# First attention pass: five of the eight one-hot blocks of the last eight sets made on GpSimd

## The edit

In the last eight sets (96 to 103), five of the eight one-hot blocks are made by GpSimd, after it has issued all of its gathers, and three by VectorE. GpSimd waits for the sums of set s-2 before it writes set s, as VectorE does. A new semaphore, `mp_done`, tells TensorE that the five blocks are there. Lines that start with # name where a part stands.

```diff
-            LAG, RG = 8, 12
+            LAG, RG, PM = 8, 12, 5
...
 # GpSimd block, after the loop that issues all gathers
+                    for s in range(SETS - LAG, SETS):
+                        pool.wait_ge(sum_done, 4 * (s - 1))
+                        for k in range(PM):
+                            ins = nc.gpsimd.tensor_scalar(M[s % 2][:, k * P:(k + 1) * P], iota_row[:],
+                                                          drel[:, 8 * s + k:8 * s + k + 1], None, ALU.is_equal)
+                        ins.then_inc(mp_done, 1)
...
 # VectorE, weigh(s)
                         if s >= 2:
                             dve.wait_ge(sum_done, 4 * (s - 1))
-                        for k in range(8):
+                        for k in range(PM if s >= SETS - LAG else 0, 8):
                             ins = dve.tensor_scalar(M[s % 2][:, k * P:(k + 1) * P], iota_row[:],
                                                     drel[:, 8 * s + k:8 * s + k + 1], None, ALU.is_equal)
                         ins.then_inc(m_done, 1)
...
 # TensorE, sums(s, half)
+                        if s >= SETS - LAG:
+                            pe.wait_ge(mp_done, s - (SETS - LAG) + 1)
                         for u in range(2 * half, 2 * half + 2):
                             ss = 4 * s + u
```

More of the change, by code:

```diff
@@ L625, in stage_gat @@
              fx_done, pq_ready, t3_done, p_done, d_done, t4_done, ex_done, scale_done, m_done, y_done, sum_done,
-             add_done, copy_done, s_row) = (sem("f_" + x) for x in (
+             add_done, copy_done, mp_done, s_row) = (sem("f_" + x) for x in (
                  "mt", "ab", "mm", "rd", "e", "t1", "x", "mask", "f", "t2", "r", "dr", "fx", "pr", "t3", "p", "d", "t4",
-                 "ex", "sc", "m", "y", "sum", "add", "cp", "row"))
+                 "ex", "sc", "m", "y", "sum", "add", "cp", "mp", "row"))
             rows = drel_rows.rearrange("j e -> (j e)").unsqueeze(0)
```

## The program it belongs to

```python
xl = (x @ W).reshape(N, 8, 16)
e = leaky_relu(a_src[src] + a_dst[dst], 0.2)
ex = exp(e - segment_max(e, dst)[dst])
out = segment_sum(alpha[:, :, None] * xl[src], dst)   # alpha = ex / segment_sum(ex, dst)[dst]
```

## Where the time went without the edit

| quantity | value |
|---|---|
| time, median of 3 runs | 7441.63 us (7435.65 to 7728.36) |
| the profiled execution's own time | 7464.53 us |
| span of the profiled execution | 7462.8 us |
| one-hot blocks of this pass, VectorE: count, median, first and last start | 832, 279 ns, 205.9 to 1487.2 us |
| gathers of this pass, GpSimd: count, busy, mean | 832, 864.4 us, 1039 ns |
| sums of this pass, TensorE: count, busy, mean | 1664, 420.4 us, 431 ns |
| last of the adds of this pass, start | 1492.23 us |

### Profiler output for the unedited kernel

The page is one execution under the profiler, slowest core; times in us unless marked ns, Lnnn a source line. Parts: engine busy times, 40 slices in busy tenths (PEclk is TensorE's granted clock), DMA queues, the critical chain, the costliest instruction groups (busy, mean ns, idle before and its releaser), DMA issues. The chain is left out here.

```text
span 7462.8 us, 73316 instructions
## 1 busy us (share of the span) xinstructions
PE 3700.3 (50%) x18984; PEld 3265.0 (44%) x18984; DVE 2617.7 (35%) x8721; ACT 1470.7 (20%) x3431; POOL 4020.3 (54%) x4127
## 2 busy tenths in 40 slices
PE   1555665643333330218888884555555563333335
PEld 1555555522322230117777773555555552222224
DVE  2454545542121120103333353555555553111113
ACT  1221221110000000003333333444444431000000
POOL 6566666336566650165666624555555524666662
PEclk6555555675655665657666676777778776555557
DMA  3333332231121110221211114434444421111111
GB/s 96 86 84 82 86 87 80 59 135 42 44 51 48 49 44 10 78 60 44 52 52 51 51 35 127 114 111 115 116 114 117 113 62 48 44 46 47 47 46 30
DMA packets 392257, 522.43 MB, mean 70 GB/s; under 512 B 105210, under 2 KB 275921, under 8 KB 391497
## 3 DMA queue, kind: packets, MB, share of 16 engines
q0 software_dynamic: 131200, 271.80, 14.7%
q1 hardware_dynamic: 257993, 245.82, 10.9%
q10 hardware_dynamic: 2689, 0.36, 0.0%
HBM read 473.64 MB, written 50.76 MB: 70 GB/s over the span
## 5 line engine op out<-in xcount | busy, mean ns | idle before, releaser
L1044 PE MATMUL PS<-arena,att 128*128 x3328 | 725.3, 349 | 1422.5 <-issue 1373.3
L1044 PEld LDWEIGHTS PS<-arena,att 128*128 128x128 f32 x3328 | 625.2, 257 | 1523.2 <-issue 1521.8
L1507 POOL DMA_INDIRECT arena<-tab_x,idx_a x880 | 833.7, 947 | 730.0 <-PE PS L1564 402.4
L678 POOL DMA_INDIRECT arena<-tab,idx_a x832 | 864.4, 1039 | 505.7 <-DVE att L840 254.2
L990 POOL DMA_INDIRECT arena<-tab_rel,idx_b x782 | 760.0, 972 | 598.1 <-issue 228.6
L491 POOL DMA_INDIRECT arena<-tab_rel,idx_b x782 | 743.6, 951 | 459.3 <-issue 213.1
L990 POOL DMA_INDIRECT arena<-tab_h,HT x782 | 750.0, 959 | 424.0 <-issue 232.3
L1564 PE MATMUL PS<-arena 128*128 128x129 f32 x1760 | 343.6, 354 | 669.2 <-ACT arena L1600 583.9
L1564 PEld LDWEIGHTS PS<-arena 128*128 128x128 f32 x1760 | 290.9, 250 | 725.0 <-ACT arena L1600 631.6
L583 DVE TENSOR_TENSOR arena<-arena,PS 128x128 f32 x832 | 239.8, 288 | 837.8 <-DMA arena<-tab_rel,idx_b 609.6
L1017 DVE TENSOR_SCALAR att<-iota_row,drel,wgt 128x128 f32<-128x128 f32 x832 | 219.8, 359 | 845.2 <-remote 791.9
(11 more groups left out here) (358 smaller groups left out, 5577.1 us busy)
## 6 DMA issues: line engine op xcount, KB each, us to landing
arena<-pair_d SPq DMA_DIRECT2D x220, 256.0 KB
arena<-tab_u SPq DMA_DIRECT2D x880, 64.0 KB
arena<-drel_rows SPq DMA_DIRECT2D x104, 512.0 KB
tab_rel<-arena SPq DMA_DIRECT2D x50, 512.0 KB
arena<-tab_rel,idx_b POOLq DMA_INDIRECT x1564
arena<-tab_x,idx_a POOLq DMA_INDIRECT x880
arena<-tab,idx_a POOLq DMA_INDIRECT x832
arena<-tab_h,HT POOLq DMA_INDIRECT x782
```

The lines of the kernel that those rows point to most:

```text
L678: pool.indirect_dma_start(out=G[:, o:o + 136], out_offset=None, in_=tab0, in_offset=bass.IndirectOffsetOnAxis(ap=idx_src[:, 8 * s + k:8 * ...
L1044: ins = nc.tensor.matmul(acc, M[s % RM][:, k * P:(k + 1) * P], G[:, bass.ds(e * (2 * D) + g * D, D)], start=False, stop=True, skip_group_c ...
L1507: pool.indirect_dma_start(out=G[:, o:o + D], out_offset=None, in_=tab_x, in_offset=bass.IndirectOffsetOnAxis(ap=idx_pair[:, 4 * g + u:4 * ...
```

## A guess before measuring

The prediction took VectorE to bound the last eight rounds of the first attention pass; 8.2 us saved less 1.5 us for waits and contention made 6.7 us, which it said gives 7435 us, range 7420 to 7450.

## On the chip

The kernel needs nearly the same time, 0.25% more.

| | before | after |
|---|---|---|
| time, median of 37 runs each | 7449.62 us | 7467.03 us |
| ratio after/before, 95% interval | | 1.0025 (1.0016 to 1.0034) |
| the profiled execution's own time | 7464.53 us | 7458.30 us |
| its span | 7462.8 us | 7456.5 us |

Single executions scatter widely: after from 7444.62 to 7487.22 us, before from 7426.39 to 7506.94 us. Three more of before, at 7601.66, 7728.36 and 8564.58 us, are disturbed (slow) executions and do not enter the ratio. So the two traces set side by side show the wrong sign, and a difference between two of their stages can be chance. The median of after is 17 us over that of before. The change was slower, not 7 us faster, and 7467 us lies outside the predicted range.

What follows compares the result with a forecast made beforehand.

Steps and rivals of the forecast that it cites:

- VectorE bounds this stretch; five of eight blocks fewer, 5/8 of 1.65 us in eight rounds, save 8.2 us, less 1.5 us for waits and contention: First attention pass, last eight rounds: VectorE saves 1.03 us a round, 8.2 us in all, 6.7 us after the deduction.
- The stage's end hangs on its last add: End of the first attention pass: VectorE's last add sets the stage's end, so all 8.2 us lie on VectorE's path.
- 284 to 457 ns a block: GpSimd's five blocks a round, estimated from two 128x128 forms it had run: 1.4 to 2.3 us, ready in time.
- VectorE and GpSimd hinder each other, 10 us: Last eight rounds, rival: on-chip memory contention stops VectorE for GpSimd's whole 2.3 us each round, 10 us more, 7452 us.

Runs made afterwards that it cites:

- the run meant to test it: Against the kernel before, one bare semaphore increment on GpSimd after every fourth gather of the second attention pass (220 in all): 7432.65 us against 7457.96 us, ratio 0.9969.

## Review

### Why the prediction was wrong

The main cause of the outcome: with tensor_scalar operations (the one-hot blocks) on GpSimd in the first attention pass, the kernel is slower outside the stretch they run in. The stretch itself became 3.7 us shorter, the whole 17 us longer, so some 20 us were lost elsewhere. This is shown by what was run. In the table, the second attention pass is a later pass over the edges, 3 ms on, for which GpSimd issues 880 gathers; the last column is the part of it that TensorE spent at the lower of its two granted clocks (1.2 and 2.4 GHz), from the clock records of the traces.

| first attention pass, last eight sets | ratio to before | gathers' issue, first / second attention pass | second attention pass | at the lower clock |
|---|---|---|---|---|
| the kernel before | 1 | 955 / 947 ns | 1571.9 us | 732 us |
| VectorE makes three blocks, nobody the other five | 0.9998 | 952 / 944 | 1571.5 | 739 |
| semaphore and waits only | 1.0002 | 952 / 944 | 1571.8 | 732 |
| 40 bare increments on GpSimd | 0.9997 | 952 / 944 | 1574.8 | 725 |
| 40 tensor_tensor products on GpSimd, otherwise the change | 0.9990 | 952 / 944 | 1569.1 | 747 |
| as before, but 220 bare increments on GpSimd in the second attention pass | 0.9969 | 952 / 944 | 1546.6 | 704 |
| the change: 40 tensor_scalar on GpSimd | 1.0025 | 944 / 952 | 1570.2 | 710 |
| 40 tensor_scalar, VectorE still makes all blocks | 1.0030 | 947 / 955 | 1585.5 | 801 |
| 30 tensor_scalar (six sets) | 1.0019 | 947 / 955 | 1590.7 | 765 |
| 5 tensor_scalar (one set) | 1.0036 | 944 / 952 | 1598.8 | 807 |

The ratio is of many executions, the other columns are of one profiled execution each.

- **What decides is the kind of operation, not its amount.** Five tensor_scalar cost no less than forty, and forty products cost nothing that could be measured. The six kernels without tensor_scalar on GpSimd lie at 0.9969 to 1.0002, the four with it at 1.0019 to 1.0036. One thing was not separated: the program had products of two tensors on GpSimd elsewhere and no tensor_scalar, so it may be that any kind new to the program would do the same.
- **Where the time is: a pointer, not shown.** In single profiles the second attention pass took 1569.1 to 1574.8 us in the five kernels that leave both this pass and tensor_scalar alone, and 1585.5 to 1598.8 us in three of the four with tensor_scalar. The four average 14.5 us more than the five. But the change's own profile shows 1570.2 us; that execution was 9 us under the median of its kernel. The pass over the edges before it takes 1252.3 to 1253.8 us without and 1254.5 to 1258.9 us with, 3.2 us more on average. Together that is the size of the 17 us, from one execution of each kernel, while executions of one kernel lie tens of microseconds apart.
- **The gathers' pace goes with it, and explains little.** Five stages hold gathers. In all four kernels with tensor_scalar those of the first two stages issue 8 ns faster than those of the last three; in the six without it is the other way round. (The remaining 3 ns between profiles, 944 or 947 and 952 or 955, appear on both sides.) 8 ns times the 2444 gathers of the last three stages is 20 us, times the 880 of the second attention pass 7 us, if they set the pace throughout. But then the 1614 faster gathers of the first two stages would give 13 us back, and the change's own pass of 1570.2 us has the slower pace. Issuing itself keeps GpSimd busy in the second attention pass for 830.7 to 833.7 us without and 837.3 to 840.4 us with tensor_scalar. What grows more in the three long passes is its waiting for TensorE's sums: 419.5 to 440.2 us, against 402.4 to 413.5 us in the five, 407.4 us in the change's own profile and 366.6 us in the pass of 1546.6 us. That the slower pace lengthens the pass is not shown; the run meant to test it left the pace as it was.
- **A rival that no run tests: TensorE's clock.** In this pass the granted clock goes back and forth between its two levels some hundred times, with a mean of 0.76 to 0.77 in the seven shorter passes and 0.75, 0.76 and 0.75 in the three long ones. The time at the lower level follows the length of the pass more closely than the gathers' pace does, the change's own profile and the pass of 1546.6 us included, and TensorE's busy time for the same matmuls goes with it (874.4 to 886.5 us in the three long passes, 860.3 to 871.3 in the others). Whether the lower clock lengthens the pass or comes of it stays open.

Point by point:

- **"VectorE bounds this stretch; five of eight blocks fewer, 5/8 of 1.65 us in eight rounds, save 8.2 us, less 1.5 us for waits and contention": right, and right in size.** From the first round to VectorE's last add it took 46.5 us before and 39.9 us after, 6.7 us less. With the five blocks made by nobody it took 38.9 us, 7.7 us less.
- **"The stage's end hangs on its last add": wrong, at a cost of 3.0 us.** GpSimd's last block ended at 1485.30 us, before VectorE's last add at 1490.59. But in this stage GpSimd's closing drain (the instruction that ends its part of the stage) ends 7.9 us after its last operation, and only then can GpSimd meet the barrier; that became the last arrival (1493.23 us). It was 7.9 to 8.0 us in every profile of this stage, whatever came last. VectorE then waited 4.0 us for the barrier, 1.1 us before. With GpSimd's part ended two sets earlier the wait was 1.1 us again. Net, the stretch gained 3.7 us.
- **"284 to 457 ns a block": too low.** It measured 602 ns. The estimate rested on other kinds of operation. The product of two tensors did keep to it, 454 ns. This cost little by itself, since no wait of TensorE for the blocks shows, but it made GpSimd finish later. The late drain would have shown even so: with products of 454 ns GpSimd ended 7.2 us before VectorE's last add, and VectorE waited 2.1 us for the barrier.
- **"VectorE and GpSimd hinder each other, 10 us": the strongest way to the other side, and not the one taken.** There is some contention, and GpSimd bore most of it: six of the forty blocks, which ran beside most of a VectorE product, took 1.46 to 1.67 us and not 0.60, the products themselves 1.21 to 1.31 us against 1.22. The Trainium skill, in the page "SBUF — State Buffer", section "Who interferes with whom", says that a VectorE instruction with two inputs in on-chip memory contends with a GpSimd instruction that reads it; by that rule, the trace agrees.
- **The step that failed** is one that the prediction did not write down: that a change in one stage leaves the others alone. The sum held only terms of the eight rounds. 3.7 us were gained there and some 20 us lost elsewhere (the whole is 17 us longer). No row of the profile before could have given that term, since the kernel had never run a tensor_scalar on GpSimd.
- The Trainium skill, in "GPSIMD Engine Reference", section "Instruction dispatch", says that GpSimd finds the routine of each instruction through a table in software, and that the first call of a freshly loaded one pays for a load on top. No run here shows such a load. What the runs show differs from a cost of the first call: the gathers' level is already changed 1.4 ms before the first tensor_scalar. Why a kind of operation that is in the program moves the gathers' level stays open.

### What to carry to other kernels

Work handed to an idle engine is not free because the engine is idle. Read from the profile how long the engine's closing drain takes in that very stage (for GpSimd 7.9 us here, 7.25 to 9.05 us in the stages with hundreds of gathers, 0.05 to 1.4 us in the others), and put its last operation that far ahead of the barrier. Price the work by a row of the same kind of operation. When a gain of a tenth of a per cent is at stake, look at stages that were not touched as well, over many executions: here the sign was set outside the stretch, and one later pass alone moved by 25 us when GpSimd was given 220 bare increments in it. Where GpSimd issues the gathers, try another kind of operation before giving up a hand-over: the same hand-over with a product of two tensors showed no loss (0.9990, 0.9974 to 1.0006), though that product is not the one-hot block that this kernel needs.

### What the runs showed of the hardware

- GpSimd's closing drain belongs to its stage, not to the operation before it. In the first attention pass it ended 7.91 to 7.93 us after the last operation, be it a gather, a tensor_scalar or a tensor_tensor, and 7.96 us after the last bare increment, in all ten profiles. In the other stages with hundreds of gathers it took 9.05 us (782 gathers) and 7.25 us (880 gathers), in those with few or none 0.05 to 1.4 us, 0.07 us after a tensor_tensor.
- The issue of a gather has one level for a whole stage, with the same median in each quarter of it. The level of the first two gather stages and that of the last three differ by 8 ns, and which is the higher one went in all ten profiles with whether the program has tensor_scalar on GpSimd in the first attention pass.
- A 128x128 f32 tensor_scalar takes 602 ns on GpSimd, 279 ns on VectorE, where eight in a row take 1.65 us. A tensor_tensor of that size takes 454 ns on GpSimd.
- Bare semaphore increments on GpSimd stand 78 ns apart. Between gathers they vanish in the 0.30 us pause; one after every fourth gather went with a pass 25 us shorter.
